# A graph network of four layers on one core: fewer, larger transfers in a chunk of edges

## Chip, cores and metric
One core of one Trainium2 chip. The metric is device time in microseconds (us) of one execution, median over runs. PE is TensorE, DVE is VectorE, ACT is ScalarE, POOL is GpSimd, SP is SyncE, which here only issues transfers.

## What is computed
A graph of 12,500 nodes with 16 features and 412,500 edges sorted by destination goes through four message layers. Each is "normalise the nodes, make a message for each edge from its source node, add the messages up by destination, update the nodes":

```python
edge_index = jnp.stack([src, dst])
h = jnp.maximum(_layernorm(x, axis=-1), 0.0)
x = x + _L0_gnn_ref(h, edge_index, edge_weight, L0_gnn_weight, L0_gnn_self_loop_weight)
...
x = x + _L1_gnn_ref(h, edge_attr_8, node_vec1, L1_gnn_W_msg_tp, ...)
...
x = x + _L2_gnn_ref(h, edge_attr_16, L2_gnn_Ws, L2_gnn_Wa, L2_gnn_weight, L2_gnn_w_comp, src, dst, edge_type_90)
...
x = x + _L3_gnn_ref(h, edge_attr_6, L3_gnn_kW1, ..., root_W, root_b, edge_index)
```

The messages are: in the first layer `x[src] * edge_probs * weight`; in the second a product with edge attributes, scattered by source; in the third `h[src] @ W_rel[rel_type]` times a scalar of the edge; in the fourth `nodes[src] @ w`, where `w` is a 16x16 matrix that a small network makes out of each edge's six attributes, and this is repeated four times with the same `w` (DEPTH = 4).

## The kernel before
The edges are padded to 413,696 and laid out as 128 partitions by 3,232 columns. A chunk is C = 16 columns (CE = 2,048 edges), and a pass over the edges has CHUNKS = 202 chunks. `edge_pass` makes six of the passes: "weighted" (first layer), "relational" (third), "kernel_net" (fourth layer, depth 1: it makes the matrices, uses them and writes them to DRAM as `kept`) and three times "kernel_kept" (depths 2 to 4, which read them back). The second layer has a function of its own that isn't touched.

In a chunk the rows of the source nodes come into `got` in two ways. POOL fetches J0 of the 16 columns with one indirect transfer each (`gather_chunk`, L578), by indices in `idx`, a ring of RING = 4 chunks: 12 columns, or 16 in kernel_net. The other X = 4 columns (none in kernel_net) are fetched by matrix products. Each edge's source is split into a place and a range; ACT turns the places, broadcast to all partitions, into a one-hot matrix (`place_hot`, 13 instructions, L963); PE multiplies it with the table of nodes, held in SBUF in three bf16 parts (`in_place`, 37 matmuls, L783); DVE keeps what belongs to the range (`pick`, L1034); PE folds it into rows (`in_row`, 8 matmuls, L793). DVE picks for chunk k+1 at the start of chunk k (AHEAD = 2), in the relational pass at its end (AHEAD = 1).

Then DVE makes messages. Weighted: `hot_places` (32 instructions, L1023 and L1024, for a histogram of degrees on PE), the fetched rows copied (L1042), one multiply (L1059). The others: for each of GROUPS = 4 groups of four columns a product (L1103) with the 128x1024 matrices and a reduction (L1111). A recurrence over a chunk's edge (L1139) and a scan (L1147) add up by destination; ACT copies the sums to `outb` (L943; in kernel_net DVE does, L1156).

Each engine runs its own program and they meet in semaphores.
- SP, in chunk k (`load`): the indices of chunk k+2 (L682), after the gathers that used the slot have landed; the chunk's attributes or edge weights; in kernel_kept four transfers of 512 KB of matrices (L705), each after DVE's use of its slot; then, after waits for `places_hot` and `picked_made`, the places of chunk k+AHEAD+1 (L727, 256 KB) and the ranges of chunk k+AHEAD (L731, 128 KB); in kernel_net four transfers of 512 KB to `kept`; last the sums of chunk k-2 (L736).
- POOL: waits for a free slot of `got` (`got_used` of chunk k-4, which DVE releases at L1060, L1131 or L1135; in kernel_kept for ACT's copy of chunk k-3's rows), then for the indices, then issues the gathers.
- ACT: the mask (L929) and the one-hot rows for chunk k+AHEAD+1, the copy of `got` for DVE in kernel_kept (`rows_p`), the sums. In the weighted pass it issues one transfer a chunk (`clear_starts`, 128 KB) that clears a buffer for the second layer.
- DVE: `pick` first, then the messages.

The loop that SP, POOL, ACT and DVE share is `rounds`: four chunks by hand, then a loop over rounds of four, then the rest.

Of the kernel before, what the change touches and what calls it, by code (L numbers as in the profile page):

```python
# [21 lines left out]
F32 = mybir.dt.float32  # L22
# [43 lines left out]
HOT_IS = 2.0 ** -5  # L66
ADDED = 10
# [43 lines left out]
def build(nc, a, out):  # L111
    with ExitStack() as ctx:
# [18 lines left out]
        place_row = dram("place_row", (EP + 2 * CE,))  # L131
        range_row = dram("range_row", (EP + 2 * CE,), F16)
# [3 lines left out]
        kept = [dram(f"kept{b}", (TURNS * GROUPS, P, G * DD)) for b in range(HALVES)]  # L136
# [278 lines left out]
def source_rows(nc, a, SB):  # L415

    with ExitStack() as ctx:
# [5 lines left out]
        place32, range16 = sb("place32", [P, T], F32), sb("range16", [P, T], F16)  # L423
        types_i, types16 = sb("types_i", [P, T], I32), sb("types16", [P, T], F16)
        with phase(nc, "loaded", "types_in", "types_made", "made", "stored", "dve_step") as (block, loaded, types_in, types_made, made, stored, dve_step):
            @block.sync
            def _(sp):
# [5 lines left out]
                for row, v in ((SB["place_row"], place32), (SB["range_row"], range16)):  # L433
                    sp.dma_start(row[0:EP].rearrange("(p t) -> p t", p=P), v[:, :]).then_inc(stored, 16)

                    sp.dma_start(row[EP:EP + 2 * CE].rearrange("(p t) -> p t", p=P), v[:, 0:2 * C]).then_inc(stored, 16)
                sp.wait_ge(stored, 80)

            @block.vector
            def _(dve):  # L440
                c = Chain(dve, dve_step)
                dve.wait_ge(loaded, 16)
                c.step(dve.tensor_copy(key[:, :], ti[:, :]))
                dve.wait_ge(types_in, 16)
                dve.tensor_copy(types16[:, :], types_i[:, :]).then_inc(types_made, 1)

                split_index(dve, c, key[:, :], RANGE, own[:, :], key[:, :], ti[:, :], tf[:, :])
                c.step(dve.tensor_scalar(place32[:, :], key[:, :], PLACE_SHIFT, None, ALU.add))
                dve.tensor_copy(range16[:, :], own[:, :]).then_inc(made, 1)
# [133 lines left out]
def edge_pass(nc, a, SB, kind, table):  # L583
# [16 lines left out]
    with ExitStack() as ctx:  # L600
# [5 lines left out]

        idx = sb("idx", [P, RING, C], I32)
# [4 lines left out]
        outb = sb("outb", [P, HALVES, C, F])  # L612
        if X:
            tparts = sb("tparts", [P, PIECES, KT, P], BF16)
            place_b = sb("place_b", [P, HALVES, XE])
            range_b = sb("range_b", [P, HALVES, XE], F16)
# [6 lines left out]
        if kind == "weighted":  # L623
            attr = sb("attr", [P, HALVES, C])
# [17 lines left out]
        if kind == "kernel_net":  # L642
# [7 lines left out]
        names = ["idx_in0", "idx_in1", "idx_in2", "idx_in3", "got_in0", "got_in1", "got_in2", "got_in3",  # L650
# [3 lines left out]
                 "place_in0", "place_in1", "range_in0", "range_in1", "places_hot", "in_place_made", "picked_made", "in_row_made", "fetched",  # L654
                 "kept0", "kept1", "kept2", "kept3", "mask_made", "scanned", "cleared", "w_copied", "rows_made", "rows_read", "whole_clear", "whole_in", "whole_step", "parts_made",
                 "w_in0", "w_in1", "w_in2", "w_in3", "w_in4", "w_in5", "w_in6", "w_in7"]
        with phase(nc, *names) as (block, *sems):
            S = dict(zip(names, sems))
            idx_in, got_in, got_used = ([S[f"{n}{r}"] for r in range(RING)] for n in ("idx_in", "got_in", "got_used"))
            attr_in, attr_used, stored, place_in, range_in = (  # L660
                [S[f"{n}0"], S[f"{n}1"]] for n in ("attr_in", "attr_used", "stored", "place_in", "range_in"))
            kept_out = [S[f"kept{n}"] for n in range(GROUPS)]
            w_landed = [S[f"w_in{n}"] for n in range(HALVES * GROUPS)]
# [3 lines left out]
            def _(sp):  # L667
# [10 lines left out]
                def load_idx(k, r, q, at):  # L678

                    if at is None or at >= RING:  # L680
                        sp.wait_ge(got_in[r], q * (16 * J0))
                    sp.dma_start(idx[:, r, :], a["src"][:, bass.ts(k, C)]).then_inc(idx_in[r], 16)  # L682

                def load(k, r, q, at):
# [3 lines left out]
                    if at is None or at + 2 < CHUNKS:  # L688
                        load_idx(k + 2, (r + 2) % RING, q + (r + 2) // RING, None if at is None else at + 2)
                    if not first:  # L690
                        if kind != "kernel_kept":
                            sp.wait_ge(attr_used[b], i)
                    if kind == "weighted":
                        sp.dma_start(attr[:, b, :], a["edge_weight"][:, bass.ts(k, C)]).then_inc(attr_in[b], 16)
# [1582 lines left out]
```

## Time and profile before
| what | value |
|---|---|
| median of 3 runs | 32,890.67 us (32,879.14 to 32,906.06) |
| the profiled execution | 32,937.64 us, its span 32,935.9 us |
| TensorE's granted clock, mean | 0.778 of full speed |
| instructions | 355,217 |
| bytes moved | 3,012 MB, mean 91 GB/s |

The profile is of one execution. Busy time leaves out instructions that only issue transfers or handle semaphores. "Idle before" is the time that an engine stood ahead of an instruction, and the releaser is what ended it: an instruction of another engine by line, a DMA, "issue" (nothing that the profile shows) or "remote" (an event of another engine that isn't matched to one instruction).

### The profile page before, as it was taken

What the parts mean: (1) busy time and instruction counts of PE and PEld (TensorE: products, weight loads), DVE (VectorE), ACT (ScalarE), POOL (GpSimd) and SP (SyncE); (2) the same over time, 40 slices, a digit from 0 to 9 for tenths busy, and PEclk for the clock granted to TensorE, in tenths of its full rate; (3) what the DMA queues carried; (4) which work ended last, traced back from release to release, by engine and by line L of the source; (5) the groups of instructions that cost most, each with busy time, mean ns of one, the idle gap of its engine ahead of it and who ended that gap; (6) DMA issues with size and microseconds to landing.
All of it is one profiled execution on the core that took longest, in us unless ns stands there. A gap on an engine that the chain in (4) does not pass through costs nothing. (4 is left out here: it accounts for less than half of the span.)

```text
span 32935.9 us, 355217 instructions
## 1 busy us (share of the span) xinstructions
PE 20594.2 (63%) x94810; PEld 11182.4 (34%) x94810; DVE 18134.4 (55%) x27119; ACT 11098.3 (34%) x18271; POOL 18810.3 (57%) x18077
## 2 busy tenths in 40 slices
PE   4666649999867777756666664555545555455554
PEld 2323326666534444423333332222222222222221
DVE  4333347777756565645555554555545555455554
ACT  3444411111134443311111113444434444344443
POOL 4555557777645454455555555555555555555555
PEclk8777769998888888867777776777767777677776
DMA  1111124454412222222222223444434444344443
GB/s 44 39 39 39 39 58 90 89 91 90 86 48 58 58 59 57 57 65 85 83 84 86 84 86 98 135 136 136 136 106 134 140 136 134 106 136 136 136 136 104
DMA packets 2201614, 3011.99 MB, mean 91 GB/s; under 512 B 962116, under 2 KB 1555698, under 8 KB 2173430
## 3 DMA queue, kind: packets, MB, share of 16 engines
q1 hardware_dynamic: 1367666, 2812.50, 26.6%
q0 software_dynamic: 804512, 169.87, 7.1%
q10 hardware_dynamic: 29088, 26.49, 0.2%
q14 instruction: 313, 2.56, 0.0%
q8 instruction: 35, 0.57, 0.0%
HBM read 2334.67 MB, written 672.43 MB: 91 GB/s over the span
## 5 line engine op out<-in xcount | busy, mean ns | idle before, releaser
L578 POOL DMA_INDIRECT got<-table,idx x15352 | 14869.7, 969 | 12331.8 <-issue 6585.7
L783 PE MATMUL in_place<-place_hot,tparts 128*128 128x512 fp8e4 x37370 | 10070.2, 426 | 2232.1 <-issue 1635.9
L963 ACT ACTIVATE place_hot<-place_b,far_lanes 128x512 fp8e4<-128x512 f32 x13182 | 8167.2, 707 | 71.8 <-PE in_place L783 54.9
L783 PEld LDWEIGHTS in_place<-place_hot,tparts 128*128 128x128 bf16 x37370 | 4017.8, 110 | 7499.5 <-issue 3806.9
L1111 DVE TENSOR_REDUCE msg<-prod 128x64 f32<-128x1024 f32 x4040 | 4908.4, 1215 | 103.3
L1034 DVE SCALAR_TENSOR_TENSOR picked<-range_b,range_col,in_place 128x512 f32<-128x512 f16 x1010 | 754.5, 747 | 6843.0 <-remote 5825.3
L793 PE MATMUL in_row<-fold,picked 128*128 128x16 f32 x6464 | 1119.5, 308 | 4907.5 <-DVE picked L1034 4512.5
L1529 POOL DMA_INDIRECT added<-rows,add_idx x2020 | 3276.1, 1622 | 1093.9 <-issue 1001.9
L1572 PE MATMUL acc<-hot,spread 128*128 128x392 bf16 x14544 | 2898.1, 357 | 0.0
L793 PEld LDWEIGHTS in_row<-fold,picked 128*128 128x128 f32 x6464 | 1063.8, 249 | 5369.6 <-issue 5369.4
L943 ACT ACTIVATE outb<-run 128x256 f32<-128x256 f32 (+1 forms) x1010 | 729.2, 722 | 5699.3 <-DVEq L1151 4280.7
L929 ACT ACTIVATE mask<-contz 128x256 f32 (+2 forms) x1010 | 460.1, 456 | 6062.5 <-remote 5537.7
L1094 DVE TENSOR_TENSOR wcopy<-wmat,b 128x1024 f32<-128x1024 f32 x808 | 988.5, 1223 | 2460.3 <-remote 1922.2
L1103 DVE TENSOR_TENSOR prod<-w_in,rows_p 128x1024 f32<-128x1024 f32 x1818 | 2160.5, 1216 | 21.6 <-DVE run L1147 0.7
L841 PE MATMUL wmat<-k,h 128*128 128x256 f32 x6464 | 1897.5, 446 | 366.0 <-ACT h L909 229.9
L878 PE MATMUL h2p<-h,k 128*128 128x512 f32 x1616 | 1081.5, 756 | 1555.4 <-ACT h L903 1328.1
L1572 PEld LDWEIGHTS acc<-hot,spread 128*128 128x128 bf16 x14544 | 1520.2, 107 | 1054.5 <-issue 315.7
L1103 DVE TENSOR_TENSOR prod<-wmat,got 128x1024 f32<-128x1024 f32 x808 | 970.6, 1222 | 1636.5 <-remote 1369.5
L841 PEld LDWEIGHTS wmat<-k,h 128*128 128x128 f32 x6464 | 1446.3, 228 | 1128.8 <-issue 493.8
L903 ACT ACTIVATE h<-h1p,b 128x512 f32<-128x512 f32 x808 | 555.1, 687 | 3743.9 <-remote 2399.1
L841 PE MATMUL wmat<-wrel,onehot 90*128 90x256 bf16 x9696 | 1372.6, 292 | 276.9 <-issue 166.9
L841 PEld LDWEIGHTS wmat<-wrel,onehot 90*128 90x128 bf16 x9696 | 999.9, 105 | 765.2 <-issue 313.4
(254 smaller groups left out, 17174.1 us busy)
## 6 DMA issues: line engine op xcount, KB each, us to landing
w_in<-kept SPq DMA_DIRECT2D x2424, 512.0 KB
kept<-wcopy SPq DMA_DIRECT2D x808, 512.0 KB
place_b<-place_row SPq DMA_DIRECT2D x1014, 256.0 KB
got<-table,idx POOLq DMA_INDIRECT x15352
attr<-in_edge_attr SPq DMA_DIRECT2D x202, 1024.0 KB
range_b<-range_row SPq DMA_DIRECT2D x1010, 128.0 KB
sums<-outb SPq DMA_DIRECT2D x1010, 128.0 KB
rows<-in_src_row SPq DMA_DIRECT2D x202, 640.0 KB
```

Of the source, the lines that this page charges most:

```text
L578: pool.indirect_dma_start(out=dst[:, j * width:(j + 1) * width], out_offset=None, in_=table, in_offset=bass.IndirectOffsetOnAxis(ap=idx[:, ...
L783: mm = pe.matmul(in_place[b][:, h, :], tparts[:, s, t, :], place_hot[:, b, t, h * XC:(h + 1) * XC], start=(t == 0 and s == 0), stop=(t == ...
L793: mm = pe.matmul(in_row[b][:, j * FW:(j + 1) * FW], picked[:, j * P:(j + 1) * P], fold[:, :], start=True, stop=True)
L841: mm = pe.matmul(wmat[s2][:, j * DD:(j + 1) * DD], weights[:, j * P:(j + 1) * P], moving, start=(m == 0), stop=(m == len(moving_parts) - 1))
L878: pe.matmul(h2p[n % 2][:, :], SB["k2"][:, :], h1[:, n % 2, :], start=True, stop=True).then_inc(S["h2_made"], 1)
L963: ins = act.activation(place_hot[:, b, t, :], place_b[:, b, :], ACT.Abs_reciprocal_sqrt, bias=SB["far_lanes"][:, t:t + 1], scale=HOT_SLOPE ...
L1034: dve.scalar_tensor_tensor(out=picked[:, :].rearrange("p (h e) -> p h e", h=XH), in0=range_b[:, b, :].rearrange("p (h e) -> p h e", h=XH), ...
L1094: dve.tensor_tensor(wcopy[:, g, :].rearrange("p (j d) -> p j d", j=G), wmat[g % 2][:, :].rearrange("p (j d) -> p j d", j=G), bcast(SB["b3" ...
L1103: dve.tensor_tensor(prod[:, g % 2, :].rearrange("p (j o i) -> p j o i", j=G, o=D), w.rearrange("p (j o i) -> p j o i", j=G, o=D), bcast(ro ...
L1111: c.step(dve.tensor_reduce(msg[:, b, 0:D, g * G:(g + 1) * G].rearrange("p o j -> p j o"), prod[:, g % 2, :].rearrange("p (j o i) -> p j o ...
L1529: pool.indirect_dma_start(out=SB["added"][y], out_offset=bass.IndirectOffsetOnAxis(ap=add_idx[:, b, y:y + 1], axis=0), in_=add_rows[:, b, ...
L1572: mm = pe.matmul(acc[c][:, 0:RCOLS], spread[:, b, j, s, :], hot[:, b, j, c * RCOLS:(c + 1) * RCOLS], start=False, stop=False, skip_group_c ...
```

## The change
1. The whole index array (`src_at`, 1,616 KB) is loaded into SBUF at the start of each pass by two transfers. DVE copies a chunk's 16 columns to the `idx` ring in `next_idx`, at the start of its chunk k for chunk k+2, ahead of `pick`, and POOL waits for that (`idx_made`) in place of a transfer. SP's `load_idx` goes.
2. Weighted: the edge weights are loaded whole (1,616 KB); SP's transfer a chunk goes.
3. Places and ranges lie side by side as f16 in `fetch_row`, 1,024 elements a chunk, and come as one broadcast of 256 KB into a ring of four (`fetch_b`), issued for chunk k+4 after `picked_made`. The place row was f32; its small shift moves into a constant. Two copies from DRAM to DRAM build `fetch_row`, once.
4. `outb` is a ring of four, and the sums of two chunks are stored by one transfer.
5. The matrices of kernel_net and kernel_kept move two groups at a time: two transfers of 1 MB a chunk in place of four of 512 KB.
6. Weighted: the 202 transfers that clear the buffer become one of 26 MB on ACT's queue at the start.

```diff
+                def next_idx(k, r, q, at):
+
+                    if at is None or at >= RING:
+                        dve.wait_ge(got_in[r], q * (16 * J0))
+                    dve.tensor_copy(idx[:, r, :], src_at[:, bass.ts(k, C)]).then_inc(S["idx_made"], 1)
...
+                    if at is None or at + 2 < CHUNKS:
+                        next_idx(k + 2, (r + 2) % RING, q + (r + 2) // RING, None if at is None else at + 2)
                     if X and AHEAD == 2 and (at is None or at + 1 < CHUNKS):
...
-                    pool.wait_ge(idx_in[r], (q + 1) * 16)
+                    pool.wait_ge(S["idx_made"], k + 1)
...
-                    if at is None or at + 2 < CHUNKS:
-                        load_idx(k + 2, (r + 2) % RING, q + (r + 2) // RING, None if at is None else at + 2)
...
-                        for g in range(GROUPS):
+                        for h in range(GROUPS // 2):
                             if not first:
 
-                                sp.wait_ge(w_used, (i - 1) * 8 + (4 * b + g + 3))
-                            sp.dma_start(w_in[:, b, g, :], SB["kept"][b][bass.ds(i * GROUPS + g, 1), :, :].rearrange("k p w -> (k p) w")).then_inc(w_landed[b * GROUPS + g], 16)
-                    if X and (at is None or at + AHEAD < CHUNKS):
-
-                        sp.wait_ge(S["places_hot"], k + AHEAD)
-                        sp.wait_ge(S["picked_made"], k + AHEAD)
-                        if at is None or at + AHEAD + 1 < CHUNKS:
-                            load_places(k + AHEAD + 1, (b + AHEAD + 1) % HALVES)
-                        load_ranges(k + AHEAD, (b + AHEAD) % HALVES)
+                                sp.wait_ge(w_used, (i - 1) * 8 + (4 * b + 2 * h + 4))
+                            sp.dma_start(w_in[:, b, 2 * h:2 * h + 2, :].rearrange("p g w -> p (g w)"),
+                                         SB["kept"][b][bass.ds(i * (GROUPS // 2) + h, 1), :, :].rearrange("k p w -> (k p) w")).then_inc(w_landed[b * 2 + h], 16)
+                    if X and (at is None or at + RING < CHUNKS):
+
+                        sp.wait_ge(S["picked_made"], k + 2)
+                        load_rows(k + RING, r)
...
-                    if not first:
-                        store(k - HALVES, b)
+                    if r % HALVES and (at is None or at >= RING - 1):
+                        store(k - 3, 1 - r // HALVES)
...
+                def load_rows(k, r):
+
+                    sp.dma_start(fetch_b[:, r, :], SB["fetch_row"][bass.ds(k, 1), :].rearrange("k e -> (k e)").partition_broadcast(P)).then_inc(row_in[r], 16)
+
+                def store(k, pair):
+
+                    sp.wait_ge(out_made, k + 2)
+                    sp.dma_start(sums_v[:, bass.ds(k * (C * F), HALVES * C * F)],
+                                 outb[:, pair * HALVES:(pair + 1) * HALVES, :, :].rearrange("p r j f -> p (r j f)")).then_inc(stored[pair], 16)
+
+                sp.dma_start(src_at[:, 0:HALVES * C], a["src"][:, 0:HALVES * C]).then_inc(S["first_in"], 16)
+                sp.dma_start(src_at[:, HALVES * C:T], a["src"][:, HALVES * C:T]).then_inc(S["src_in"], 16)
+                if kind == "weighted":
+                    sp.dma_start(weights[:, :], a["edge_weight"]).then_inc(S["weights_in"], 16)
...
+                if kind == "weighted":
+                    act.dma_start(SB["starts"][0:EP, :].rearrange("(p n t) f -> p n (t f)", p=P, n=CHUNKS),
+                                  bcast(SB["zero_b"][:, :].bitcast(F32), 1, CHUNKS)).then_inc(S["cleared"], 16)
```

## Rows read from the trace of the kernel before
**Rows 1.** The head of the page: busy us (share) of each engine.
```profile
PE 20594.2 (63%) x94810; PEld 11182.4 (34%) x94810; DVE 18134.4 (55%) x27119; ACT 11098.3 (34%) x18271; POOL 18810.3 (57%) x18077
```
**Rows 2.** Stages: us, busy by engine, clock, DMA share, GB/s; kept pass, six passes.
```profile
20200.00:24235.00 4035.00, 2155.56 (x8985) 1006.28 (x8983) 2213.63 (x2214) 1830.00 (x3189) 2259.95 (x2374) 0.75 0.45 135
...
sum 26539.00, PE 16333.56 PEld 8272.12 DVE 14285.24 ACT 10270.90 POOL 14593.44; mean PE 2722.26 PEld 1378.69 DVE 2380.87 ACT 1711.82 POOL 2432.24
```
**Rows 3.** Costliest groups of the page: count, busy us and mean ns, idle before.
```profile
L1034 DVE SCALAR_TENSOR_TENSOR picked<-range_b,range_col,in_place 128x512 f32<-128x512 f16 x1010 | 754.5, 747 | 6843.0 <-remote 5825.3
...
L929 ACT ACTIVATE mask<-contz 128x256 f32 (+2 forms) x1010 | 460.1, 456 | 6062.5 <-remote 5537.7
```
**Rows 4.** Timeline of POOL in a kept pass: start, us, instruction, idle before.
```profile
21982.38 0.95 POOL L578 DMA_INDIRECT got<-table,idx  x1 [10.51 <-DMA idx<-in_src]
...
22023.38 0.95 POOL L578 DMA_INDIRECT got<-table,idx  x1 [11.15 <-issue]
22024.63 0.95 POOL L578 DMA_INDIRECT got<-table,idx  x1 [0.30 <-issue]
...
22053.91 0.94 POOL L578 DMA_INDIRECT got<-table,idx  x1 [0.30 <-issue]
22064.01 0.94 POOL L578 DMA_INDIRECT got<-table,idx  x1 [9.16 <-DMA idx<-in_src]
```
**Rows 5.** Timeline of DVE in the same stretch: the picks that open chunks.
```profile
22016.41 0.75 DVE L1034 SCALAR_TENSOR_TENSOR picked<-range_b,range_col,in_place 128x512 f32<-128x512 f16 x1 [16.89 <-remote]
...
22028.66 0.75 DVE L1034 SCALAR_TENSOR_TENSOR picked<-range_b,range_col,in_place 128x512 f32<-128x512 f16 x1 [0.56 <-issue]
...
22057.69 0.75 DVE L1034 SCALAR_TENSOR_TENSOR picked<-range_b,range_col,in_place 128x512 f32<-128x512 f16 x1 [17.34 <-remote]
```
**Rows 6.** Timeline of PE in the cycle before it.
```profile
21978.07 9.43 PE L783 MATMUL in_place<-place_hot,tparts 128*128 128x512 fp8e4 x37
21988.71 1.04 PE L793 MATMUL in_row<-fold,picked 128*128 128x16 f32 x8 [1.22 <-issue]
21989.60 7.07 PE L783 MATMUL in_place<-place_hot,tparts 128*128 128x512 fp8e4 x32
...
22007.75 0.58 PE L783 MATMUL in_place<-place_hot,tparts 128*128 128x512 fp8e4 x1 [2.21 <-issue]
22017.30 1.01 PE L793 MATMUL in_row<-fold,picked 128*128 128x16 f32 x4 [8.96 <-DVE picked L1034]
```
**Rows 7.** Start of a kept pass: first and last of 48 gathers, and DVE's pick.
```profile
20122.35 0.95 POOL L578 DMA_INDIRECT got<-table,idx  x1 [26.34 <-DMA idx<-in_src]
...
20185.04 0.95 POOL L578 DMA_INDIRECT got<-table,idx  x1 [0.30 <-issue]
20191.56 0.75 DVE L1034 SCALAR_TENSOR_TENSOR picked<-range_b,range_col,in_place 128x512 f32<-128x512 f16 x1 [36.02 <-remote]
```
**Rows 8.** Waits of POOL in the relational pass: us in total, times, longest.
```profile
POOL got L578 <- DVEq L1131: 1654.7, 198, 16.1
```
**Rows 9.** Timeline of DVE in the relational pass: a stall and a chunk's end.
```profile
11021.95 1.23 DVE L1103 TENSOR_TENSOR prod<-wmat,got 128x1024 f32<-128x1024 f32 x1 [8.99 <-remote]
...
11027.42 1.22 DVE L1111 TENSOR_REDUCE msg<-prod 128x64 f32<-128x1024 f32 x1
...
11031.34 0.75 DVE L1034 SCALAR_TENSOR_TENSOR picked<-range_b,range_col,in_place 128x512 f32<-128x512 f16 x1 [0.33 <-DVE run L1147]
```
**Rows 10.** Timeline of DVE in the weighted pass.
```profile
3000.86 0.59 DVE L1059 TENSOR_TENSOR msg<-got,attr 128x256 f32<-128x256 f32 x1 [1.20 <-DVE got L1042]
...
3002.09 0.69 DVE L1147 TENSOR_TENSOR_SCAN run<-mask,msg 128x256 f32<-128x256 f32 x1
```
**Rows 11.** Groups of DVE by form: count, busy us and mean ns, idle before.
```profile
L1103 DVE TENSOR_TENSOR prod<-w_in,rows_p 128x1024 f32<-128x1024 f32 x1818 | 2160.5, 1216 | 21.6 <-DVE run L1147 0.7
...
L1042 DVE COPY got<-in_row 128x68 f32<-128x68 f32 x202 | 46.5, 230 | 11.3
```
**Rows 12.** DMA queues: ACT's, with the clears (packets, MB, share of 16 engines' span).
```profile
q10 hardware_dynamic: 29088, 26.49, 0.2%
```

More of the change, by code:

```diff
@@ L66 @@
 HOT_IS = 2.0 ** -5
+FETCH = 4 * P
 ADDED = 10
@@ L135, in build @@
         type_row = dram("type_row", (EP,), F16)
-        kept = [dram(f"kept{b}", (TURNS * GROUPS, P, G * DD)) for b in range(HALVES)]
+        kept = [dram(f"kept{b}", (TURNS * GROUPS // 2, P, 2 * G * DD)) for b in range(HALVES)]
         x = sb("x", [P, NQ * D])
@@ L422, in source_rows @@
         key, own = sb("rows_key", [P, T], F32), sb("rows_own", [P, T], F32)
-        place32, range16 = sb("place32", [P, T], F32), sb("range16", [P, T], F16)
+        place16, range16 = tf[:, 0:T // 2].bitcast(F16), tf[:, T // 2:T].bitcast(F16)
         types_i, types16 = sb("types_i", [P, T], I32), sb("types16", [P, T], F16)
-        with phase(nc, "loaded", "types_in", "types_made", "made", "stored", "dve_step") as (block, loaded, types_in, types_made, made, stored, dve_step):
+        with phase(nc, "loaded", "types_in", "types_made", "made", "rowed", "stored", "dve_step") as (block, loaded, types_in, types_made, made, rowed, stored, dve_step):
             @block.sync
@@ L447, in _ @@
                 split_index(dve, c, key[:, :], RANGE, own[:, :], key[:, :], ti[:, :], tf[:, :])
-                c.step(dve.tensor_scalar(place32[:, :], key[:, :], PLACE_SHIFT, None, ALU.add))
-                dve.tensor_copy(range16[:, :], own[:, :]).then_inc(made, 1)
+                c.step(dve.tensor_copy(place16, key[:, :]))
+                dve.tensor_copy(range16, own[:, :]).then_inc(made, 1)
 def relation_weights(nc, a, SB):
@@ L623, in edge_pass @@
         if kind == "weighted":
-            attr = sb("attr", [P, HALVES, C])
+            weights = sb("weights", [P, T])
             hist = ps("hist", [P, 512])[:, 0:NQ]
@@ L718, in keep @@
                 def keep(k, b, i):
-                    for g in range(GROUPS):
-                        sp.wait_ge(S["w_copied"], k * GROUPS + g + 3)
-                        sp.dma_start(SB["kept"][b][bass.ds(i * GROUPS + g, 1), :, :].rearrange("k p w -> (k p) w"),
-                                     wcopy[:, g, :]).then_inc(kept_out[g], 16)
-                def load_places(k, b):
-                    sp.dma_start(place_b[:, b, :], SB["place_row"][bass.ds(k * CE + J0 * P, XE)].partition_broadcast(P)).then_inc(place_in[b], 16)
@@ L929, in spread_mask, with turn_out @@
                     act.activation(mask[:, b, :, :], bcast(contz[:, bass.ts(k, C)], 1, F), ACT.Copy).then_inc(S["mask_made"], 1)
-                def clear_starts(k):
-                    if kind == "weighted":
-                        act.dma_start(SB["starts"][0:EP, :].rearrange("(p t) f -> p (t f)", p=P)[:, bass.ts(k, C * D)],
-                                      SB["zero_b"][:, :].bitcast(F32)).then_inc(S["cleared"], 16)
-                def turn_out(k, b, i, first):
-                    clear_starts(k)
+                def turn_out(k, b, r, q, first):
                     act.wait_ge(S["scanned"], k + 1)
                     if not first:
-                        act.wait_ge(stored[b], i * 16)
-                    act.activation(outb[:, b, :, :].rearrange("p j f -> p f j"), run[:, b, :, :], ACT.Copy).then_inc(out_made, 1)
+                        act.wait_ge(stored[r // HALVES], q * 16)
+                    act.activation(outb[:, r, :, :].rearrange("p j f -> p f j"), run[:, b, :, :], ACT.Copy).then_inc(out_made, 1)
                 def rows_over(k, b, r, q, first):
@@ L1152, in chunk @@
                     else:
-                        if not first:
-                            dve.wait_ge(stored[b], i * 16)
-                        dve.tensor_copy(outb[:, b, :, :].rearrange("p j f -> p f j"), run[:, b, :, :]).then_inc(out_made, 1)
+                        if at is None or at >= RING:
+                            dve.wait_ge(stored[r // HALVES], q * 16)
+                        dve.tensor_copy(outb[:, r, :, :].rearrange("p j f -> p f j"), run[:, b, :, :]).then_inc(out_made, 1)
                     if X and AHEAD == 1 and (at is None or at + 1 < CHUNKS):
-                        pick(k + 1, 1 - b, i + b)
+                        pick(k + 1, 1 - b, (r + 1) % RING)
                     assert c.n == per_chunk, c.n
@@ L1178, in split_table @@
                     ins.then_inc(S["parts_made"], 1)
+                dve.wait_ge(S["first_in"], 16)
+                for k in range(HALVES):
+                    next_idx(k, k, 0, k)
                 if X:
@@ L1186, in _ @@
                     hot_relations(0, 0, 0, 0)
+                dve.wait_ge(S["src_in"], 16)
+                if kind == "weighted":
+                    dve.wait_ge(S["weights_in"], 16)
                 rounds(dve, chunk)
```

121 lines of the change are left out of this document (54 added, 67 removed).

## The prediction
> **What bounds the kernel now.** I read the head of the page first: over a span of 32,935.9 us no engine is busy for more than 63% of it [rows 1], so no engine's sum sets the time. The busy times by stage say where to look next. The six edge passes hold 26,539 of the 32,936 us. Of the three passes with kept matrices, which are alike, the one shown takes 4,035 us, 20.0 us for each of 202 chunks, and there POOL is busy 2,260 us, PE 2,156, DVE 2,214 and ACT 1,830 [rows 2]. None of them fills the chunk either, so something makes them take turns. The costliest groups name it. DVE's `pick` (L1034) waited 6,843 us in all, 5,825 of them for a remote event, and ACT's mask (L929), which waits beside it, 6,062 [rows 3].
>
> The timeline of one cycle in a kept pass shows what that event is. POOL issues a gather every 1.25 us, 24 in a burst, from 22,023.38 to 22,054.85, and then rests 9.16 us [rows 4]. DVE starts a chunk at 22,016.41 and another at 22,028.66, each about 12 us of work, and then stands for 17.34 us until 22,057.69, which is 2.8 us after the last gather ended [rows 5]. The burst before that one began at 21,982.38 [rows 4]. In it PE ended one chunk's 37 `in_place` matmuls (9.43 us for all, so some 20 of them inside the burst), then 8 of `in_row` and 32 of the next chunk's `in_place`, all back to back. From 21,997 on, some 60 matmuls and 15 us into the burst, they came one in 2.2 to 2.8 us, until the gathers stopped at 22,012; PE's next work is at 22,017.30, behind the `pick` that had waited for `in_place` [rows 6]. So: **a burst of gathers starves PE after some 60 matmuls, and `pick` gets its `in_place` only some 3 to 4 us after the burst is over.** The chunk that got stuck lacked 5 of 37. Two chunks come out of a cycle of 41.3 us (22,016.41 to 22,057.69).
>
> The start of a kept pass shows it without a cycle behind it: 48 gathers run from 20,122.35 to 20,185.99, and `pick` stands 36.02 us until 20,191.56 [rows 7].
>
> What matters is therefore when POOL may begin its next burst, and how long the burst is. In the relational pass its trigger is DVE's release of a slot, for which it waited in 198 chunks [rows 8]; by the code it is the same at L1060 in the weighted pass and at L1135 in kernel_net. In the kept passes the index transfer ends POOL's rest in one cycle and something unnamed in another [rows 4].
>
> **The change part by part.**
> *Indices.* Two transfers a pass put the whole index array into SBUF, and DVE copies 16 columns to the ring at the start of each chunk, ahead of `pick`. POOL then waits for that copy. Before, POOL could be up to four chunks ahead; now it starts chunk k+2 when DVE starts chunk k. Behind the waiting gather on POOL's queue stands nothing else.
> The phase in a kept cycle moves. Today the burst begins 7.0 us after DVE's release (22,016.41 to 22,023.38) [rows 4, 5]. The copy for the released chunk has by then been made, as it stands ahead of the waiting `pick`, so POOL's next trigger is the start of the following chunk, 12.25 us after release. From there two cases bound the cost. If PE gets stuck in the chunk that begins with the burst, the cycle is 12.25 + 24 x 1.25 + 2.8 = 45.1 us for two chunks, 22.5 each, +2.5 on 20.0. If it gets stuck one chunk later, POOL has been triggered a third time: 12.25 + 36 x 1.25 + 2.8 = 60.1 us for three, 20.0 each, no change. PE's 60 matmuls of rows 6 speak for the second, as a chunk needs 45 (8 and 37): the chunk beside the burst's start gets through, the one after it has 15 and lacks 30. Twelve more trickle through in the 31 us that the burst still lasts (one in 2.5 us), and the last 18 take some 4 us more than the 2.8. Then the cycle is 64 us for three, 21.3 each. I take +1.3 x 606 = **+790 us** (0 to +1,520).
> Relational: the trigger moves from the end of the last reduce (11,028.6) past the multiply, the recurrence, the scan and `pick` to 11,032.0, 3.4 us later [rows 9]. In return PE's work lies earlier in the burst. 0 to +690. Of the 3.4, `pick`'s 0.75 comes early for PE too, which leaves 2.7, and between that and nothing no row decides; the middle, 1.35 x 202 = **+270**. Weighted: from the multiply (L1059, to 3,001.45) to the scan's end (3,002.78) [rows 10], 1.3 us later; -240 (if its bursts come down to 12, below) to +263; half of the upper end, as the later trigger is certain and PE's gain is not: **+130**. In kernel_net the trigger L1135 already stands at the chunk's end: **0** (to +200).
> The copy itself: the nearest row is a copy of 128x68 at 0.23 us [rows 11], an upper bound for 128x16. It is on the path where DVE is not waiting anyway, half of the chunks: 606 x 0.23 = **+139** (0 to 279).
> Beside DVE's work of rows 5 the gathers of rows 4 keep their 1.25 us. The Trainium skill speaks against a DVE copy here (SBUF — State Buffer, Who interferes with whom): a copy in a two-port mode keeps GpSimd from writing descriptors. No run here shows it for this copy; by it the gathers would wait for as long as the copies last, which lies within the 279.
> *Start of a pass.* With 24 instead of 48 gathers allowed, the 36 us stall loses up to 24 x 1.25 = 30 us [rows 7], in the four passes with such a start: 4 x -30 = **-120** (0 to -150). The index array (1,616 KB) at the 135 GB/s of a kept pass takes 12 us [rows 2]; DVE's table split covers it: 0 (to +71).
> *Rows of places and ranges, sums, edge weights.* By the code they take SP's instructions of a kept chunk from some 28 to 14. SP is not what ends DVE's waits, and the weights in SBUF take no DVE time away: 0. The cover is PE's stall; if that went, SP would be nearer to the path with the longer list than with this one. The merged load is issued once the slot's `pick` is done, with a ring of four a chunk or more ahead of its use: 0.
> *Matrices two groups at a time.* Same bytes, half the issues. DVE's products with the loaded matrices waited 21.6 us in all [rows 11]; the wait for both groups of a half makes the load some 2.4 us (a product and a reduce, 1.2 each) later, within the slack of a chunk: 0 (to +100).
> *The clears.* 202 transfers of the weighted pass become one of 26.5 MB. Its queue holds 0.2% of 16 engines over the span, 66 us [rows 12]; at 135 GB/s it is 196. Gathers of the first chunks share the engines with it: **+66** (0 to 196). ACT loses 202 issues that lay in its idle time: 0.
>
> Sum: 790 + 270 + 130 + 139 - 120 + 66 = +1,275 us on the profiled execution's 32,937.64, so 34,213. That execution is 47 us above the median of the runs shown (32,890.67); against the median I say **34,170 us**, +3.9%.
>
> **Rivals.**
> *Shorter bursts, faster (0.28).* POOL can't run two chunks ahead of its trigger, so a burst may come down to one chunk's 12 gathers in each chunk. Then a chunk is a burst, the release and the trigger: 15.0 + 2.8 + 0.23 + 0.75 = 18.8 us. That is -1.2 x 808 (weighted and kept) = -970; with 139 - 120 + 66 = +85 it is 32,010 us. For it: in the relational pass POOL waits once in almost every chunk, so its bursts hold 12 [rows 8], and DVE's stall there is 8.99 us instead of 17.34 [rows 5, 9]. Against: a chunk of 12.25 us is shorter than a burst of 15, so the second trigger comes before the first burst is over. It decides where the chunk beside a burst takes more than 15 us.
> *Fewer transfers relieve the burst (0.12).* If what starves PE is all traffic together, SP's share falls by half, and the stalls go. The floor is POOL's own 15 us a chunk: -5.0 x 808 = -4,040, some 28,850 us; half of it 30,870. Against: at the start of a kept pass `pick` stands 36 us with a single round of SP's loads beside 48 gathers [rows 7]. The Trainium skill (DMA: Bandwidth & Descriptors, Rules for kernel authors) says to coalesce many small transfers, as under 64 KB one pays mostly overhead; the index transfers are of 8 KB, and by that rule this change is a gain.
> *No change (0.10).* The cycle takes three chunks in 60.1 us, and the small terms cancel: 32,890. This includes a change that doesn't do what it says, where SP's queue was never in the way and the index wait only changes its name.
>
> **How the numbers follow.** 0.50 for the forecast, whose own range by its ends is 32,500 to 36,200. A measurement of this kernel tells 0.2% (66 us) from no change. Faster by more: 0.28 + 0.12 = 0.40; within: 0.10; slower: 0.50. The range takes in the forecast but its far end, no change, and the case of shorter bursts with 300 us below it; it leaves out the relief and the top: 31,700 to 35,700.
>
> **What would show it.** Right: POOL's waits name the copy at the start of DVE's chunk; in the kept passes the burst begins with a DVE chunk, bursts hold 24 or 36 gathers, the period is 21 to 22.5 us; the mask and `pick` still wait for remote events, for longer than 5,800 us in all. Wrong: bursts of 12 and a period below 19; PE's `in_place` back to back beside gathers. The weighted pass would show the clear as a slow first 66 to 196 us.

## The result and the profile after

The changed kernel takes 34,110 us in the median of 8 runs (34,012 to 34,220), the kernel before 32,892 us beside it (8 runs): a ratio of 1.037, 95% interval 1.0352 to 1.0387. The time is within 0.2% of the forecast; not all of its steps are, as the experiments show.

The head of the page and the groups that answer to [rows 1] and [rows 3]. DVE is busy 145 us more (it has 1,212 instructions more, the copies), the others within 75 us of before; what has grown is waiting:

```profile
span 34140.8 us, 340134 instructions
...
PE 20529.2 (60%) x94810; PEld 11247.3 (33%) x94810; DVE 18279.3 (54%) x28331; ACT 11112.5 (33%) x18271; POOL 18736.0 (55%) x18077
...
L583 POOL DMA_INDIRECT got<-table,idx x15352 | 14752.4, 961 | 13877.2 <-DVE idx L1013 9299.5
...
L1021 DVE SCALAR_TENSOR_TENSOR picked<-fetch_b,range_col,in_place 128x512 f32<-128x512 f16 x1010 | 754.8, 747 | 7182.2 <-remote 6165.2
...
L915 ACT ACTIVATE mask<-contz 128x256 f32 (+2 forms) x1010 | 461.4, 457 | 7157.6 <-remote 6211.4
```

POOL now waits 9,300 us for DVE's index copy. `pick` and the mask wait longer for a remote event than before (6,165 and 6,211 us).

Stages of the changed kernel. Each window goes from the first scan of a pass to its last (201 chunk steps); the columns are us, busy time of PE, its weight loads, DVE, ACT and POOL, granted clock, DMA share and GB/s. In order: weighted, relational, kernel_net and the three kept passes.

```profile
296.00:4525.00 4229.00, 2524.64 (x12210) 1226.90 (x12207) 1609.54 (x7636) 1787.92 (x2988) 2271.85 (x2388) 0.75 0.12 24
9450.00:14373.00 4923.00, 3834.12 (x18628) 2103.73 (x18625) 2825.56 (x3614) 1886.92 (x2988) 2294.61 (x2388) 0.79 0.19 50
14621.00:20298.00 5677.00, 3725.12 (x9616) 1989.03 (x9616) 3205.74 (x3417) 1082.14 (x1601) 3176.58 (x3184) 0.76 0.26 85
20514.00:24857.00 4343.00, 2074.25 (x8974) 1012.98 (x8972) 2250.32 (x2411) 1832.97 (x3188) 2258.85 (x2388) 0.74 0.38 119
25075.00:29379.00 4304.00, 2073.10 (x8972) 1012.50 (x8970) 2251.30 (x2409) 1832.47 (x3188) 2258.49 (x2388) 0.74 0.38 120
29598.00:33952.00 4354.00, 2077.62 (x8970) 1013.46 (x8968) 2250.73 (x2410) 1833.59 (x3188) 2258.18 (x2388) 0.73 0.38 118
```

The same for the kernel before, without the first kept pass, which is in [rows 2]:

```profile
268.00:4268.00 4000.00, 2487.30 (x12218) 1215.51 (x12217) 1597.68 (x7435) 1782.11 (x2990) 2295.41 (x2376) 0.78 0.18 39
9307.00:13988.00 4681.00, 3633.21 (x18638) 2036.18 (x18636) 2826.92 (x3417) 1886.58 (x2988) 2322.11 (x2376) 0.85 0.22 58
14257.00:19964.00 5707.00, 3709.53 (x9624) 1978.73 (x9623) 3194.76 (x3217) 1082.05 (x1601) 3151.58 (x3168) 0.76 0.27 85
24475.00:28499.00 4024.00, 2167.85 (x8976) 1012.96 (x8973) 2211.94 (x2211) 1831.28 (x3188) 2259.87 (x2372) 0.75 0.45 135
28739.00:32747.00 4008.00, 2142.72 (x8974) 1002.94 (x8972) 2211.51 (x2209) 1830.28 (x3188) 2261.78 (x2372) 0.76 0.45 135
```

So the weighted pass lost 229 us, the relational 242, kernel_net gained 30, and the kept passes lost about 308, 280 and 346: +1,375 together. The span grew by 1,205. The other -170 lies between the windows: 114 us from the end of the weighted pass to the first scan of the relational (9,307 - 4,268 = 5,039 before, 9,450 - 4,525 = 4,925 after), some 20 us at the start of each of the four later passes, and +28 at the start of the weighted one. Of the 114 us, 97 lie in the second layer's own loop, which the change doesn't touch (4,246 us from its first scan to its last before, 4,149 after; why is open), and 16 behind it, up to the first scan of the relational pass.

A kept cycle, after: DVE's picks and copies, PE, POOL. The stall of 17.34 us of [rows 5] is 21.28 us here.

```profile
22032.55 0.17 DVE L1013 COPY idx<-src_at 128x16 int32 x1 [0.28 <-DVE run L1134]
22032.77 0.75 DVE L1021 SCALAR_TENSOR_TENSOR picked<-fetch_b,range_col,in_place 128x512 f32<-128x512 f16 x1
22033.51 0.94 POOL L583 DMA_INDIRECT got<-table,idx  x1 [9.13 <-DVE idx L1013]
22033.66 1.03 PE L779 MATMUL in_row<-fold,picked 128*128 128x16 f32 x8 [0.93 <-DVE picked L1021]
22034.55 8.15 PE L769 MATMUL in_place<-place_hot,tparts 128*128 128x512 fp8e4 x37
22045.19 0.17 DVE L1013 COPY idx<-src_at 128x16 int32 x1 [0.75 <-DVE run L1134]
22066.64 0.75 DVE L1021 SCALAR_TENSOR_TENSOR picked<-fetch_b,range_col,in_place 128x512 f32<-128x512 f16 x1 [21.28 <-remote]
```

And POOL from the second half of that burst on:

```profile
22044.74 0.94 POOL L583 DMA_INDIRECT got<-table,idx  x1 [0.31 <-issue]
22045.99 0.94 POOL L583 DMA_INDIRECT got<-table,idx  x1 [0.30 <-issue]
...
22062.22 0.94 POOL L583 DMA_INDIRECT got<-table,idx  x1 [0.31 <-issue]
22079.66 0.94 POOL L583 DMA_INDIRECT got<-table,idx  x1 [16.50 <-DVE idx L1013]
```

The reader is to see three things. The burst begins with DVE's chunk, 0.8 us after the copy. The copy at 22,045.19 stands ahead of the `pick` that has to wait, so POOL goes on for 12 more gathers, to 22,063.2. And PE has all 45 matmuls behind it at 22,042.7, 9 us into the burst, one after the other without a gap; `pick`, which waits for nothing else that is new, starts at 22,066.6, 24 us later and 3.5 us after the last gather. That it waits for PE's signal is in the trace itself: the event of the semaphore that PE's last matmul raises stands at 22,066.53. POOL then rests 16.50 us, where it rested 9 to 11 in [rows 4].

The copies shown take 0.17 us, and the gathers beside the one at 22,045.19 keep their 1.25 us. Beside others the gather is longer:

```profile
22220.58 1.27 POOL L583 DMA_INDIRECT got<-table,idx  x1 [0.30 <-issue]
22221.85 0.17 DVE L1013 COPY idx<-src_at 128x16 int32 x1 [0.75 <-DVE run L1134]
```

In the three kept passes 60 of the 336 gathers with a copy between their start and the next one's took over 1 us (up to 1.39, where the usual one takes 0.94), and one of the 6,528 others did. That fits the caution that the prediction took from the Trainium skill (SBUF — State Buffer, Who interferes with whom), and comes to some 16 us in all for the three passes; which of the two holds up the other these rows don't tell.

### The profile page after: what moved, and what is told of

Same layout as the page of the kernel before. It is cut to its first block and busy times, and to the rows that moved or that the text cites. A ratio compares the mean times of both kernels' runs of the same rounds, so it can differ in the third digit from the quotient of the medians.

```text
span 34140.8 us, 340134 instructions
## 1 busy us (share of the span) xinstructions
PE 20529.2 (60%) x94810; PEld 11247.3 (33%) x94810; DVE 18279.3 (54%) x28331; ACT 11112.5 (33%) x18271; POOL 18736.0 (55%) x18077
## 3 DMA queue, kind: packets, MB, share of 16 engines
q1 hardware_dynamic: 701514, 2680.96, 23.3%
## 5 line engine op out<-in xcount | busy, mean ns | idle before, releaser
L769 PE MATMUL in_place<-place_hot,tparts 128*128 128x512 fp8e4 x37370 | 9943.7, 426 | 1395.7 <-issue 747.2
L942 ACT ACTIVATE place_hot<-fetch_b,far_lanes 128x512 fp8e4<-128x512 f16 x13182 | 8163.6, 706 | 130.3 <-PE in_place L769 87.3
L1021 DVE SCALAR_TENSOR_TENSOR picked<-fetch_b,range_col,in_place 128x512 f32<-128x512 f16 x1010 | 754.8, 747 | 7182.2 <-remote 6165.2
L1090 DVE TENSOR_TENSOR prod<-w_in,rows_p 128x1024 f32<-128x1024 f32 x1818 | 2160.7, 1216 | 21.6 <-DVE run L1134 0.7
L827 PE MATMUL wmat<-wrel,onehot 90*128 90x256 bf16 x9696 | 1472.8, 298 | 390.8 <-issue 364.3
```

The costliest lines, as they stand in the source:

```text
L769: mm = pe.matmul(in_place[b][:, h, :], tparts[:, s, t, :], place_hot[:, b, t, h * XC:(h + 1) * XC], start=(t == 0 and s == 0), stop=(t == ...
L827: mm = pe.matmul(wmat[s2][:, j * DD:(j + 1) * DD], weights[:, j * P:(j + 1) * P], moving, start=(m == 0), stop=(m == len(moving_parts) - 1))
L942: ins = act.activation(place_hot[:, b, t, :], fetch_b[:, r, 0:XE], ACT.Abs_reciprocal_sqrt, bias=SB["far_lanes"][:, t:t + 1], scale=HOT_SL ...
L1021: dve.scalar_tensor_tensor(out=picked[:, :].rearrange("p (h e) -> p h e", h=XH), in0=fetch_b[:, r, FETCH:2 * FETCH].rearrange("p (h e) -> ...
L1090: dve.tensor_tensor(prod[:, g % 2, :].rearrange("p (j o i) -> p j o i", j=G, o=D), w.rearrange("p (j o i) -> p j o i", j=G, o=D), bcast(ro ...
```

## The experiments

The runs were made on several chips, on which the kernel before took 32,927 to 33,277 us; so each is given as its ratio to the kernel before beside it, where it was timed. Periods of a chunk are a window's time, first scan to last, through 201.

**e1: the copy behind `pick`.**
```diff
+                    if X and AHEAD == 2 and (at is None or at + 1 < CHUNKS):
+                        pick(k + 1, 1 - b, (r + 1) % RING)
                     if at is None or at + 2 < CHUNKS:
                         next_idx(k + 2, (r + 2) % RING, q + (r + 2) // RING, None if at is None else at + 2)
-                    if X and AHEAD == 2 and (at is None or at + 1 < CHUNKS):
-                        pick(k + 1, 1 - b, (r + 1) % RING)
```


> The changed kernel with DVE's index copy moved from ahead of pick to behind it. Theory (PE's signal that falls late in a burst of gathers arrives only some 3.4 us after the burst, and the copy ahead of the waiting pick lengthens every burst to two chunks): the copy now waits with pick, so a burst holds one chunk's 12 gathers; a kept chunk takes 15.0 + 3.4 + about 0.5 = 18.9 us where it takes 21.6, -1,640 us over 606 chunks; the weighted pass falls from 21.0 to about 19, -400 us; relational and kernel_net keep their periods. In all 31,900 to 32,500 us. Rival (POOL is short of lead: what the change lost is how far POOL runs ahead): POOL starts 0.75 us and the wait of pick later than now, so the kernel gets slower, 34,500 us or more.

Measured: 32,196 us, ratio 0.968 (0.9664 to 0.9696). Kept chunks take 18.8 us in all three passes, weighted 18.9; relational (25.0) and kernel_net (28.6) stay long. Timeline of DVE and POOL in a kept pass:

```profile
22004.32 0.75 DVE L1021 SCALAR_TENSOR_TENSOR picked<-fetch_b,range_col,in_place 128x512 f32<-128x512 f16 x1 [7.05 <-remote]
22004.99 0.17 DVE L1013 COPY idx<-src_at 128x16 int32 x1
22005.94 0.94 POOL L583 DMA_INDIRECT got<-table,idx  x1 [4.16 <-DVE idx L1013]
...
22023.13 0.75 DVE L1021 SCALAR_TENSOR_TENSOR picked<-fetch_b,range_col,in_place 128x512 f32<-128x512 f16 x1 [7.06 <-remote]
22023.79 0.17 DVE L1013 COPY idx<-src_at 128x16 int32 x1
22024.74 0.94 POOL L583 DMA_INDIRECT got<-table,idx  x1 [4.13 <-DVE idx L1013]
```

`pick` now waits 7 us in every chunk, not 21 in every second; POOL rests 4 us. Two lines that change places turn a loss of 3.7% (on the first chip) into a gain of 3.2%. The rival (POOL lacks lead) falls: it got its trigger later, and the kernel is faster.

**e2 and e3: the index part and the rest, apart.** e2 takes the index array, its loads and the copy out of the changed kernel:
```diff
-                        next_idx(k + 2, (r + 2) % RING, q + (r + 2) // RING, None if at is None else at + 2)
...
+                        load_idx(k + 2, (r + 2) % RING, q + (r + 2) // RING, None if at is None else at + 2)
...
-                    pool.wait_ge(S["idx_made"], k + 1)
+                    pool.wait_ge(idx_in[r], (q + 1) * 16)
```
e3 makes the reverse edit in the kernel before.

> The changed kernel with the index transfers of before (one of 8 KB a chunk, issued by SP) in place of the index array in SBUF and DVE's copy; all other parts of the change stay. Theory (the index copy carries the whole loss): 32,700 to 33,000 us, kept chunks of 19.8 to 20.2 us. Rival (a larger transfer carries it: matrices of 1 MB, the merged row, the single clear): it stays above 33,500 us.

> The kernel before with the index array in SBUF and DVE's copy alone, nothing else of the change. Theory (the index copy carries the whole loss): 34,000 to 34,300 us, kept chunks of about 21.6 us. Rival (the larger transfers carry part of it, or give something back that the copy took): 33,000 to 33,600 us, or above 34,500.

Measured: e2 33,736 us, ratio 1.0137 (1.0119 to 1.0155); e3 35,624 us, ratio 1.0712 (1.0694 to 1.073). The copy costs most, but neither number is the one expected, and both fall on the rival's side, though its bounds in us were set for a kernel before that takes 386 us less: the other parts alone make the kernel slower by 1.4%, and the copy alone by 7.1%, more than the whole change. e3's kept chunks take 23.4 us: with few exceptions `pick` comes 4.0 to 4.7 us after the burst of 24. In the changed kernel it comes between 8 us before the end of the burst and 4 after it. Something seemed to give time back.

In e2 PE itself falls behind. In the two cycles from 21,716 us on, its matmuls that lie later than some 15 us in the burst come one in 2 to 3 us, much as in [rows 6], and `pick` follows the last of them at once. The end of the first:

```profile
21749.24 0.59 PE L776 MATMUL in_place<-place_hot,tparts 128*128 128x512 fp8e4 x1 [1.51 <-issue]
21750.64 1.44 PE L776 MATMUL in_place<-place_hot,tparts 128*128 128x512 fp8e4 x3 [0.81 <-issue]
21752.20 0.75 DVE L1022 SCALAR_TENSOR_TENSOR picked<-fetch_b,range_col,in_place 128x512 f32<-128x512 f16 x1 [16.02 <-PE in_place L776]
```

**e5: is it the ring of rows, or the matrices?** One part undone in each of two kept passes of the changed kernel.
```diff
+    LEAD = 3 if depth == 2 else RING
+    SINGLE = depth == 3
...
+                        if LEAD < RING:
+                            sp.wait_ge(S["places_hot"], k + 2)
+                        load_rows(k + LEAD, (r + LEAD) % RING)
```


> The changed kernel, with one part undone in each of two kept passes. Depth 1 is left as it is; in depth 2 the rows of places and ranges are loaded three chunks ahead and behind places_hot as before, not four; in depth 3 the matrices are read one group at a time (four transfers of 512 KB a chunk). The index copy alone made a kept chunk 23.4 us, the whole change makes it 21.6, so something gives 1.8 us back. If it is the deeper ring of rows: 21.6, 23.0 to 23.4, 21.6 us a chunk in depths 1, 2, 3. If it is the fewer transfers of matrices: 21.6, 21.6, 22.8 to 23.4. If it is the sum of all transfers: both rise, each by under 1.2.

The windows of the three kept passes:

```profile
20602.00:25267.00 4665.00, 2084.06 (x8974) 1015.52 (x8972) 2250.69 (x2411) 1833.34 (x3188) 2263.36 (x2388) 0.72 0.35 111
25484.00:30158.00 4674.00, 2083.72 (x8972) 1015.67 (x8970) 2251.12 (x2411) 1833.83 (x3188) 2262.57 (x2388) 0.72 0.36 110
30375.00:35065.00 4690.00, 2086.35 (x8973) 1015.31 (x8971) 2252.57 (x2411) 1834.47 (x3188) 2261.60 (x2388) 0.72 0.37 110
```

None of the three cases: 23.2, 23.3 and 23.3 us, and the pass that was left as in the change has the long period as well. It is one execution, 35,256 us against 33,222. So neither part shows there in a kept chunk by more than about 0.1 us.

**e7 and e10: the two kernels again, on other chips.**

> The kernel before, unchanged, for its profile on the chip of these runs, whose time for it was 33,277 us earlier, 1.2% above that of the first chip. If the chips differ in the granted clock: every pass is longer by about 1%. If the cycle of bursts falls out otherwise: one or two passes carry it.

> The changed kernel, unchanged, beside the kernel before on the chip of these runs. In e5 the kept pass that was left as in the change took 23.2 us a chunk here, where the profile on the first chip shows 21.6. If the chip makes that difference: ratio to before 1.055 to 1.065, kept chunks of 23.2 us. If the edits of e5 made it: 1.035 to 1.04 and 21.6 us.

e7, on the chip of e5: 33,230 us; relational 23.9 and kernel_net 28.9 us a chunk, where the first profile has 23.3 and 28.4, and kept 20.2: two passes carry most of it. e10, on a third chip: 34,235 us against 32,927, ratio 1.0408 (1.038 to 1.0435), kept 21.3 to 21.7. That is neither forecast in full: the kept periods of the first profile, with a ratio a little above it. How late the signal comes after a burst differs from run to run or from chip to chip, and what the copy costs with it (21.6 or 23.2 us a kept chunk). Which of the two it is, or whether e5's small edits made its 23.2 us, stays open, since no kernel with the copy ahead of `pick` was profiled twice on one chip. The record gives e1 to e3 and e11, e12 the same chip number, 6, with 33,277 and 32,946 us for the kernel before. So the difference between e3 and the whole change can't be put down to a part of the change.

**e4: half the gathers.** The kept passes gather 6 of the 12 columns, and the other 6 stay zero.
```diff
+    JG = 6 if kind == "kernel_kept" else J0
...
+                    gather_chunk(pool, got[:, r, :], W, table, idx[:, r, :], got_in[r], JG)
```


> The changed kernel with 6 instead of 12 gathers a chunk in the three kept passes (the other 6 columns stay zero); all work of PE, DVE, ACT and SP stays. Theory (bursts hold the signals back): a burst lasts 7.5 us and is over before PE's signal, so the long waits of pick go and a kept chunk takes 12.1 to 13 us, as the fast chunks do: 28,400 to 29,000 us. Rival (the loads of matrices or the work of PE make the stalls, and the bursts only lie beside them): the long waits stay and a kept chunk takes over 17 us, over 31,300 us.

```profile
20623.00:23087.00 2464.00, 1996.95 (x8975) 942.96 (x8972) 2234.72 (x2411) 1806.80 (x3188) 1129.43 (x1194) 0.91 0.64 205
```

28,660 us in one execution, 12.3 us a kept chunk, with all work of PE, DVE and ACT in it and 205 GB/s on the DMA engines. The loads of matrices and PE's own work don't make the stalls; the gathers do.

**e8: the copy behind `pick` in the kernel before**, nothing else of the change.

> The kernel before with the index array in SBUF and DVE's copy behind pick; nothing else of the change. Theory (one chunk's burst, its release and the trigger set the period, and the other parts matter little then): kept and weighted 18.8 to 19.1 us a chunk as in e1, ratio to before 0.965 to 0.975. Rival (the other parts of the change are needed for it: with rows three deep and 28 of SP's instructions a chunk the chain behind the release is longer): kept 19.8 us or more, ratio 0.99 or above.

Measured: 32,420 us, ratio 0.976 (0.9743 to 0.9776), just above the range; kept 18.9, weighted 19.1. So the placing brings 2.4% by itself. The other parts may bring the rest up to e1's 3.2%; the two runs were on two chips.

**e6: smaller bursts in the other two passes.**
```diff
                             product(g)
+                            if kind == "kernel_net" and g == GROUPS - 1:
+                                ahead(0)
                             reduce(g - 1)
+                            if kind == "relational" and g == 2:
+                                ahead(1)
```


> The kernel of e1 (copy behind pick), with two more changes of place. In kernel_net the copy stands behind the last product of the chunk; in the relational pass the 12 columns are copied in two halves, 6 at the chunk's start and 6 behind the third product, and POOL gathers 6 at a time. Theory (what a burst costs is set by how many gathers follow one another): kernel_net goes by bursts of 16, 20.0 + 3.4 + 1 to 3 = 24 to 26.6 us a chunk where it takes 28.4; relational by bursts of 6, 20 to 21.5 us where it takes 25.0; weighted and kept 18.8 as in e1. In all 30,500 to 31,700 us, ratio to before 0.925 to 0.955. Rival (the two bursts join again, or PE's own work sets these two passes): their periods stay within 0.5 us and the ratio is that of e1, 0.968.

Measured: 31,096 us, ratio 0.9358 (0.9343 to 0.9374). Relational falls to 20.75 us, though not for the reason given: its two halves still join into bursts of 12, and only their start has moved, to the third product. kernel_net misses: 27.6 us, still by bursts of 32, since DVE passes the copy twice before it has to wait.

**e9 and e12: let POOL rest.** POOL waits until the gathers of the chunk before have landed. In e9 it does so in kernel_net and the kept passes of e6's kernel (in two of them after each 6); in e12 in all edge passes of the kernel before:
```diff
                     pool.sem_inc(S["turn_open"], 1)
+                    if at != 0:
+                        pool.wait_ge(got_in[(r - 1) % RING], (q + 1 if r else q) * (16 * J0))
+                        pool.sem_inc(S["turn_open"], 1)
                     gather_chunk(pool, got[:, r, :], W, table, idx[:, r, :], got_in[r], J0)
```


> The kernel of e6 with rests between gathers: POOL goes on only when the gathers issued so far have landed in SBUF. kernel_net: a rest after each chunk's 16; kept depth 1: copy ahead of pick as in the change, a rest after each 12; kept depth 2: copy ahead of pick, a rest after each 6; kept depth 3: copy behind pick, a rest after each 6; weighted and relational as in e6. Theory (PE's late signals come through whenever POOL's gathers have drained, whatever is asked for next): depth 1, which without rests takes 23.2 us a chunk on this chip, falls to 18 to 20; depth 2 and 3 are set by POOL, 15.0 and two rests of some 2 to 2.5 us, 19 to 20; kernel_net falls from 27.6 to 22.5 to 25. Rival (what counts is the work that POOL is given in one go, or a rest of over 3 us): depth 1 stays above 21.5, depth 2 above 21, depth 3 takes the two rests on top, 22.5 to 24, and kernel_net stays above 27.

> The kernel before with one thing added: POOL starts a chunk's gathers only when those of the chunk before have landed. No part of the change. Theory (a burst of more than one chunk's gathers is what costs, with whatever trigger): kept and weighted 18.7 to 19.3 us a chunk where they take 20.1, kernel_net 23.6 to 24.5 where it takes 28.4 to 28.9, relational as it is; in all 30,700 to 31,300 us, ratio 0.935 to 0.95. Rival (the lead of up to four chunks that the rest takes away was worth something, or the index transfers hold POOL up then): kept 20 us or more, ratio 0.97 or above.

e9: 30,870 us, ratio 0.9383 (0.9368 to 0.9399). kernel_net 23.6 us; kept depth 1, with the copy ahead of `pick` as in the change, 18.8; depths 2 and 3 20.4, a little over the range, as the two rests take 3 us each. e12: 31,059 us, ratio 0.9421 (0.9407 to 0.9436); weighted 19.4 (a little over its range), relational 23.2, kernel_net 23.9, kept 18.9 to 19.2 us. Windows of e9, kernel_net and kept depth 1:

```profile
13250.00:17995.00 4745.00, 3642.59 (x9628) 1991.81 (x9626) 3205.28 (x3417) 1086.12 (x1603) 3218.20 (x3205) 0.83 0.31 102
18211.00:21995.00 3784.00, 2206.67 (x8972) 1063.59 (x8970) 2249.04 (x2411) 1835.99 (x3188) 2265.14 (x2388) 0.77 0.44 136
```

And the first gather behind a rest in kept depth 1, on POOL's timeline:

```profile
20011.87 0.94 POOL L583 DMA_INDIRECT got<-table,idx  x1 [2.20 <-DMA got<-table,idx]
```

The kernel before had the same fault as the change, only milder. A kept chunk takes 15.0 us of gathers and what POOL rests. In the first kept pass, first scan to last, POOL of the kernel before rested 141 times and 1,056 us in all (23 rests were under 2 us, 79 over 6); changed, 99 times and 1,360 us; in e12 199 times and 832; in e1 199 times and 820. So a rest after each chunk's gathers, about half of them of 2 to 3 us in e12, costs less than it saves, even where the copy stretches POOL's permission to two chunks. It shortens the delay of PE's signal and doesn't end it: in e9's kept depth 1, over the waits of `pick` above 4 us, the median from PE's last matmul to `pick` is 8.7 us, where the changed kernel has 21.7 in that pass, and 120 of these 136 waits end only after POOL has begun the next burst.

**e11: the parts that helped, together.** e6 with the rest in kernel_net alone.

> The kernel of e6 with a rest of POOL until landed after each chunk's 16 gathers in kernel_net, and nowhere else: kept 18.8, weighted 18.8, relational 20.3 to 20.8, kernel_net 23.6 us a chunk, as each showed by itself. In all 30,150 to 30,400 us, ratio to before 0.912 to 0.92. If the parts hang together (the rest in kernel_net sets free what another pass pays for): 0.93 or above.

30,091 us, a little under the range, ratio 0.9139 (0.9127 to 0.9152), within it: the fastest here, 8.6% below the kernel before and, by the ratios, 12% below the change (0.9139 / 1.037). Its windows (weighted, relational, kernel_net, kept depth 1):

```profile
292.00:4049.00 3757.00, 2589.84 (x12203) 1334.08 (x12202) 1529.52 (x7634) 1777.36 (x2989) 2299.31 (x2396) 0.77 0.12 27
8965.00:13058.00 4093.00, 3390.77 (x18637) 2048.56 (x18635) 2854.55 (x3814) 1887.01 (x2988) 2445.46 (x2391) 0.85 0.22 60
13270.00:18010.00 4740.00, 3678.99 (x9627) 2000.35 (x9625) 3205.79 (x3417) 1085.75 (x1602) 3238.09 (x3206) 0.83 0.30 102
18224.00:21966.00 3742.00, 2368.30 (x8966) 1146.82 (x8964) 2226.69 (x2410) 1837.61 (x3188) 2265.35 (x2393) 0.77 0.42 138
```

## Why the prediction came out, and which of its steps failed

*The bound.* That gathers in bursts hold the other engines up, and that POOL's trigger sets the time, held: e4, e1 and e12 each show it. That the bursts do it by starving PE after some 60 matmuls did not hold for the changed kernel. There PE had done all 45, without a gap, and its signal was still 24 us late; in its three kept passes one step in 21,514 from an `in_place` matmul to the next of the same chunk is over 0.7 us, in the kernel before 746. `in_place` back to back beside gathers was named as a sign of being wrong. The rows before held a warning. In the very cycle of the 17.34 us stall of [rows 5], PE was done 15.5 us ahead of `pick`, and the burst, read as one of 24, was two of 12 with a pause:

```profile
22039.94 1.16 POOL L578 DMA_INDIRECT got<-table,idx  x1 [1.85 <-issue]
22041.79 0.38 PE L783 MATMUL in_place<-place_hot,tparts 128*128 128x512 fp8e4 x1 [0.36 <-issue]
22058.58 1.86 PE L793 MATMUL in_row<-fold,picked 128*128 128x16 f32 x8 [16.42 <-DVE picked L1034]
```

*Kept passes.* The term was +790 us, it measured +308 + 280 + 346 = +934. The step that failed is the choice between the two bounds: the text let the chunk beside the burst's start get through, as it counted PE's matmuls and not the delay of the signal, and took a cycle of three chunks and 64 us. The profile has cycles of two chunks and 24 gathers, the first bound (45.1 us), with 43 us on the mean, because the signal at times comes before the burst is quite over. That the wrong cycle has nearly the period of the right one, 21.3 us a chunk and 21.6, is luck. The later trigger, 12 us after release, is as the text had it: POOL's rest of 9 to 11 us became 9 to 17.

*Relational* +270, measured +242; *kernel_net* 0, measured -30. *Weighted* +130, measured +229: mis-sized. It is 1.1 us a chunk, near the 1.3 by which the trigger comes later; the text took half of that, against a gain of PE that no row here shows. Bursts of 24 are about as many as before (44 against 48).

*The copy* at 0.17 us instead of 0.23 is in these windows already. *Starts:* -120 and +66 for the clears were forecast; the later passes gained some 20 us each, the weighted lost 28, so -54 stands against about -56 (-84 and +28). The -114 ahead of the relational pass had no term.

*The total.* The windows of the six passes came out at +1,375 against +1,329 forecast (the terms of the passes and the copy), what lies between them at -170 against -54. These misses have opposite signs, and that the total is as near as 0.2% is in part luck.

*The rest of the change at nothing.* This is not borne out: e2 makes it +1.4%, with a relational pass of 25.5 us a chunk (23.9 in e7, on another chip) that goes in part by bursts of 24 (35 of its 164). In the sum with the copy it doesn't show. The rule of the Trainium skill that the prediction weighed (DMA: Bandwidth & Descriptors, Rules for kernel authors: coalesce small transfers) pays nothing here: packets fall from 2,201,614 to 1,705,042 in e2, and with the old index transfers left in place the kernel is 1.4% slower, as the time hangs on POOL's bursts.

*The rivals.* Shorter bursts (18.8 us a kept chunk) were worked out rightly and given 0.28; the change as it was written doesn't reach them, since the copy stands ahead of the wait, and e1 reaches them to the tenth of a microsecond.

## What to carry to other kernels

When one engine's work goes in a loop of its own that others only permit, look at where the permission is given: ahead of a wait, it is given for the next round as well, and two rounds run together. If a stall always ends a few microseconds after another engine's long run of transfers, take that run apart before making transfers fewer or larger; one added wait on POOL's own gathers was worth 5.8% here, where a shorter list of SP's transfers was worth nothing by itself (e2). And a range of runs on several chips can differ by more than the part that is being looked for.

## What was not expected of the hardware

PE's matmuls were over, as the profile records them, and their event still came up to 24 us later, near the end of POOL's gathers; a rest of 2 to 3 us after each 12 gathers brings it, in the median of the long waits, from 21.7 to 8.7 us (e9, kept depth 1). How late it comes varied: from 8 us before the burst's end to 4 after it in two profiles (the change and e10), some 4 us after it in nearly every cycle in two others (e3 and e5), and with it the period of a kept chunk (21.6 or 23.2 us). In other kernels the matmuls themselves come slowly, late in a burst ([rows 6], e2). By what way the gathers hold either back no run here shows.
